# Graph layer and mixture of experts: a tenth counted unit in the first gather pass, counts in two banks

## The edit

Units go from 9 to 10, so that 140 tiles are counted and 702 fetched in pass 1. From a point behind the last kept root block on, the counts of a part alternate between banks 4 and 6. The plan lets three counts instead of two stand beside one tile and may run ahead of TensorE's slot by 2.0 us in place of 0.6. At the end of the pass, the clearings of the node rows (in the layout that pass 2 uses for its sums) go from VectorE to ScalarE; the groups behind the pass share one degree, divisor and inverse; the last three H rows have places of their own; VectorE reads the last block numbers ahead, in one go. ScalarE's order behind the pass is changed to match.

```diff
-UD, UN = 14, 9
+UD, UN = 14, 10
...
+                elif kind == "empty":
+                    blocks = part_blocks(n % NQ)
+                    e.wait_ge(s_dense, products_to(n))
+                    cleared = by_block[:, blocks[0]:blocks[-1] + 1, W1:W2]
+                    e.activation(cleared, cleared, ACT.Copy, scale=0.0).then_inc(s_even, 1)
...
-            e.activation(spread[n % 2][:, 0:w], ps[4][:, 0:w], ACT.Copy).then_inc(s_spread, 1)
+            e.activation(spread[n % 2][:, 0:w], ps[count_bank[n]][:, 0:w], ACT.Copy).then_inc(s_spread, 1)
...
+        def h_row(r):
+
+            if r >= NB - 3:
+                return (late[:, 0:D], late[:, D:2 * D], bias_all)[r - NB + 3]
+            return pre[:, r % PR, :]
...
                 if i == 0:
-                    if n == 0:
+                    before = [m for m in range(n) if count_bank[m] == count_bank[n]]
+                    if before:
+                        e.wait_ge(s_spread, before[-1] + 1)
+                    elif count_bank[n] == 6:
+                        e.wait_ge(s_rA, 1 + NB)
+                    else:
                         e.wait_ge(s_list, CC)
-                    else:
-                        e.wait_ge(s_spread, n)
...
-            elif kind == "empty":
-                blocks = part_blocks(q)
-                e.wait_ge(s_dense, products_to(n))
-                e.memset(by_block[:, blocks[0]:blocks[-1] + 1, W1:W2], 0.0).then_inc(s_v, 1)
-                v.up()
...
-        PE_SLOT, MM, COUNT, TURN, ROOT = 1.25, 0.44, 0.23, 0.14, 0.5
-        BY_SLOT, FROM_Z, OVER = 2, 30, 0.6
+        count_bank = {}
+        PE_SLOT, MM, COUNT, TURN, ROOT = 1.25, 0.43, 0.22, 0.13, 0.5
+        BY_SLOT, FROM_Z, OVER = 3, 30, 2.0
+        PLACES_AHEAD = 12
...
-                            after = [("move", n - 1, 1)] if n else []
+                            if queue[0][2] == 0:
+                                two = n and g > max(kept_slots) + 2
+                                count_bank[n] = 10 - count_bank[n - 1] if two else 4
+                            before = [m for m in range(n) if count_bank[m] == count_bank[n]]
+                            after = [("move", before[-1], 1)] if before else []
...
-                                dense_dve.setdefault(g + 2, []).append(("empty", n))
+                                dense_act.append((g + 2, "empty", n))
...
+                if i == 0 and s == NSTEPS[0] - PLACES_AHEAD:
+                    dve_root_places(h_after[0][2] if len(h_after[0]) > 2 else h_groups[h_after[0][0]][0], NB)
...
-                h_after += stages
+                h_after += stages if ranks[0] <= last_whole + 1 else stages[3:]
...
+            halves = [("half", r) for ranks in behind for r in ranks]
             for k, ranks in enumerate(behind):
+                if 2 <= k and ranks[0] < NB - 3:
+                    act_order.extend(("half", r) for r in behind[k - 2])
+                    halves = halves[len(behind[k - 2]):]
                 act_order.extend(("relu", r) for r in ranks)
-                if k:
-                    act_order.extend(("half", r) for r in behind[k - 1])
-            act_order.extend(("half", r) for r in behind[-1])
+            act_order.extend(halves)
...
+            if stage != "sum" and b0 > last_whole:
+                z = NB
...
-                    if g >= 2:
+                    if 2 <= g and b0 < NB - 3:
                         e.wait_ge(s_hout[g % 2], h_written(g - 2))
                         e.wait_ge(s_half, h_groups[g - 2][-1] + 1)
```

More of the change, by code:

```diff
@@ L326, in gnn_moe_kernel @@
         per_edge = stats[:, :, :].rearrange("p b s -> p (b s)")
-        assert 2 * DT + 2 * UD <= NB * 6
+        assert 2 * DT <= NB * 6 and 2 * UD <= 2 * NB
         col_of_edge, digit_of_edge = (per_edge[:, i * DT:(i + 1) * DT] for i in range(2))
-        col_in_part = [per_edge[:, 2 * DT + i * UD:2 * DT + (i + 1) * UD] for i in range(2)]
+        per_part = mv[:, :, :].rearrange("p b s -> p (b s)")
+        col_in_part = [per_part[:, i * UD:(i + 1) * UD] for i in range(2)]
         z_again = by_block[:, :, W1:W1 + D]
@@ L530, in gnn_moe_kernel @@
         s_pad = sem("route_constants_set")
-        s_even = sem("half_width_tables_made")
+        s_even = sem("z_emptied_and_half_width_tables_made")
         s_b3 = sem("biases_turned_and_spread_by_pe")
@@ L1464, in act_odd_part @@
             e.activation(odd_part, odd_part, ACT.Copy, bias=-ROUND).then_inc(s_odd, 1)
+        def h_row(r):
+            if r >= NB - 3:
+                return (late[:, 0:D], late[:, D:2 * D], bias_all)[r - NB + 3]
+            return pre[:, r % PR, :]
         def act_h(e, b):
-            row = pre[:, b % PR, :]
+            row = h_row(b)
             e.wait_ge(s_pre, b + 1)
@@ L1472, in act_half @@
             e.wait_ge(s_h, b + 1)
-            e.activation(by_block[:, b, 0:D], pre[:, b % PR, :], ACT.Copy, scale=deg[:, b:b + 1]).then_inc(s_half, 1)
+            e.activation(by_block[:, b, 0:D], h_row(b), ACT.Copy, scale=deg[:, b:b + 1]).then_inc(s_half, 1)
         def act_pass_2(e):
@@ L1558, in pe_dense @@
                     e.wait_ge(s_odd_col, k + 1)
-                e.matmul(ps[4][:, 0:w], lane_hots[:, i, :], col_hots[k % NC][:, 0:w], start=(i == 0),
+                e.matmul(ps[count_bank[n]][:, 0:w], lane_hots[:, i, :], col_hots[k % NC][:, 0:w], start=(i == 0),
                          stop=(i == UD - 1)).then_inc(s_counts, 1)
@@ L1645, in plan_dense @@
             slot, made_at, busy = {}, [], 0.0
+            kept_slots = [g for s, (g, _, _) in enumerate(all_steps[0]) if s in kept_at]
             for g in range(NTG):
@@ L1698, in plan_dense @@
             assert not any(waiting.values()) and max(dense_dve) < NTG, {k: len(q) for k, q in waiting.items()}
+            assert set(count_bank.values()) == {4, 6}
         def place_group(t, u):
@@ L1729, in dve_pass @@
                 e.wait_ge(s_half, NB)
-                e.wait_ge(s_v, v.n)
+                e.wait_ge(s_even, NQ)
             else:
@@ L1857, in gnn_moe_kernel, with dve_root_places @@
         node_flat = node[:, :, :].rearrange("p b d -> p (b d)")
+        roots_at = {}
+        def dve_root_places(a, z):
+            _, places = nc.values_load_multi_w_load_instructions(
+                perm[0:1, a:z], engines=[mybir.EngineType.DVE], min_val=0,
+                max_val=(NB - 1) * D, skip_runtime_bounds_check_because="a block's number is below NB")
+            roots_at.update(zip(range(a, z), places))
         def dve_h(e, g, stage, r=None):
             b0, z = h_groups[g][0], h_groups[g][-1] + 1
+            if stage != "sum" and b0 > last_whole:
+                z = NB
             if stage == "degree":
@@ L1882, in dve_h @@
                     e.wait_ge(s_v, v.n)
-                    if g >= 2:
+                    if 2 <= g and b0 < NB - 3:
                         e.wait_ge(s_hout[g % 2], h_written(g - 2))
                         e.wait_ge(s_half, h_groups[g - 2][-1] + 1)
-                root = nc.values_load(perm[0:1, r:r + 1], engines=[mybir.EngineType.DVE], min_val=0,
-                                      max_val=(NB - 1) * D, skip_runtime_bounds_check_because="a block's number is below NB")
-                e.scalar_tensor_tensor(pre[:, r % PR, :], by_block[:, r, 0:D], rden[:, r:r + 1],
+                if r not in roots_at:
+                    dve_root_places(r, h_groups[g][-1] + 1)
+                root = roots_at[r]
+                e.scalar_tensor_tensor(h_row(r), by_block[:, r, 0:D], rden[:, r:r + 1],
                                        node_flat[:, bass.ds(root, D)], ALU.mult, ALU.add).then_inc(s_pre, 1)
@@ L1910, in sp_h @@
                 g = [r in ranks for ranks in h_groups].index(True)
-                e.dma_start(rows_of(h_table, place), pre[:, r % PR, :]).then_inc(s_hout[g % 2], 16)
+                e.dma_start(rows_of(h_table, place), h_row(r)).then_inc(s_hout[g % 2], 16)
         plan, span_of, span_no = [], {}, {}
@@ L2540, in dve_tiles @@
             if (s, q) == (0, 0):
-                e.wait_ge(s_even, 3)
+                e.wait_ge(s_even, NQ + 3)
                 e.wait_ge(s_pad, 1)
```

## The computation

```python
edge_index = jnp.stack([src, dst])          # 106,250 edges, 6,250 nodes, D = 256
x = x + gnn(layernorm(x), edge_index, W_root, W_neigh, b)
x = x + ffn(layernorm(x))                   # 6 experts, the best 2 of each token

def gnn(X, edge_index, W_root, W_neigh, b):
    row, col = edge_index
    denom = maximum(segment_sum(ones, row), 1)[:, None]
    neigh_mean = segment_sum(X[col], row) / denom       # pass 1
    H = relu(X @ W_root + neigh_mean @ W_neigh + b)
    diffs = abs(H[row] - H[col]) ** 2
    return tanh(segment_sum(diffs, row) / denom)        # pass 2
```

## Where the time went without the edit

| | before |
|---|---|
| median of three runs | 2717.03 us |
| profiled execution, time | 2721.44 us |
| profiled execution, span | 2719.7 us |
| TensorE busy | 2377.5 us (87%) |
| VectorE busy | 2133.6 us (78%) |
| ScalarE busy | 1518.1 us (56%) |
| GpSimd busy | 1902.4 us (70%) |
| granted TensorE clock, mean | 0.933 |

### Its profile

The page is one execution under the profiler, slowest core; times in us unless marked ns, Lnnn a source line. Parts: engine busy times, 40 slices in busy tenths (PEclk is TensorE's granted clock), DMA queues, the critical chain, the costliest instruction groups (busy, mean ns, idle before and its releaser), DMA issues.

```text
span 2719.7 us, 40104 instructions
## 1 busy us (share of the span) xinstructions
PE 2377.5 (87%) x10428; PEld 1420.9 (52%) x10428; DVE 2133.6 (78%) x5855; ACT 1518.1 (56%) x3459; POOL 1902.4 (70%) x1895
## 2 busy tenths in 40 slices
PE   6677599999888898885999999999999988899996
PEld 4465366666655565553333333333333333499996
DVE  8999578777777777785788888888888898655466
ACT  7799367676787777783333333333333333465553
POOL 2378677767767777674777777777777777767772
PEclk8599699999999999997989998989999999999998
DMA  4244533333433333333544344343434444332356
GB/s 133 96 133 105 165 105 105 98 95 101 123 105 106 106 98 110 103 105 113 161 118 126 112 128 118 112 125 118 128 113 126 120 122 124 96 108 91 99 193 205
DMA packets 173408, 322.95 MB, mean 119 GB/s; under 512 B 43404, under 2 KB 112888, under 8 KB 172926
## 3 DMA queue, kind: packets, MB, share of 16 engines
q0 software_dynamic: 94176, 232.64, 29.8%
q1 hardware_dynamic: 76702, 85.65, 9.5%
q10 hardware_dynamic: 2304, 2.10, 0.2%
HBM read 269.84 MB, written 40.96 MB: 114 GB/s over the span
## 4 chain that ended last, share of the span: by engine, by line
PE 48%; DVE 21%; issue 10%; ACT 9%; DMA 7%; POOL 3%; DVEq 2%; SPq 0%; ACTq 0%; POOLq 0%
PE ps L1502 24%; DVE big L1775 9%; PE ps L1582 6%; PE ps L2768 6%; DMA arena<-h_table,graph 5%; PE ps L1559 4%; PE ps L2750 3%; POOL arena L1417 3%; DVE graph L1767 2%; ACT arena L1453 2%; ACT big L886 2%; PE ps L1787 1%; DVEq L1720 1%; ACT sixth L1453 1%; ACT arena L1462 1%
## 5 line engine op out<-in xcount | busy, mean ns | idle before, releaser
L1502 PE MATMUL ps<-arena,graph 128*128 128x512 f32 (+3 forms) x3704 | 1422.6, 537 | 162.6 <-DVE graph L1767 151.2
L1775 DVE TENSOR_TENSOR big<-ps,big 128x512 f32 (+1 forms) x1852 | 1044.7, 564 | 109.8 <-PE ps L1502 79.0
L1502 PEld LDWEIGHTS ps<-arena,graph 128*128 128x128 f32 (+1 forms) x3704 | 614.7, 195 | 849.5 <-DVE graph L1767 587.4
L1417 POOL DMA_INDIRECT arena<-h_table,graph x842 | 816.0, 969 | 285.6 <-issue 139.7
L1417 POOL DMA_INDIRECT arena<-xn_table,graph x716 | 687.0, 959 | 278.7 <-PE ps L1502 139.0
L1481 ACT ACTIVATE arena<-arena 128x256 f32<-128x256 f32 x842 | 347.8, 416 | 670.2 <-DMA arena<-h_table,graph 640.7
L1767 DVE TENSOR_SCALAR graph<-iota,graph 128x128 f32<-128x128 f32 x1558 | 471.1, 302 | 167.5 <-ACT arena L1481 114.9
L1582 PE MATMUL ps<-big,arena 128*128 128x258 f32 x882 | 251.9, 386 | 0.0
L1453 ACT ACTIVATE arena<-late,stats 128x512 f16<-128x512 f16 (+1 forms) x294 | 195.1, 663 | 84.9 <-DVE stats L1601 73.9
L1559 PE MATMUL ps<-arena 128*128 128x512 f16 (+1 forms) x588 | 179.2, 362 | 39.9 <-ACT arena L1445 20.7
L1456 ACT ACTIVATE arena<-arena,ones 128x512 f16<-128x512 f16 (+1 forms) x294 | 198.7, 676 | 9.5
(11 more groups left out here) (388 smaller groups left out, 2759.5 us busy)
## 6 DMA issues: line engine op xcount, KB each, us to landing
arena<-h_table,graph POOLq DMA_INDIRECT x842, 2.7
big<-y_by_token SPq DMA_DIRECT2D x48, 256.0 KB, 4.3
arena<-xn_table,graph POOLq DMA_INDIRECT x716, 2.8
big<-graph SPq DMA_DIRECT2D x10, 848.0 KB
h_table<-late SPq DMA_DIRECT2D x49, 128.0 KB
late<-h_table SPq DMA_DIRECT2D x49, 128.0 KB
xn_table<-late SPq DMA_DIRECT2D x12, 512.0 KB, 2.8
big<-xn_table SPq DMA_DIRECT2D x6, 1024.0 KB, 7.8
```

What stands on the lines that cost most here:

```text
L1417: e.indirect_dma_start(out=row, out_offset=None, in_=table, in_offset=bass.IndirectOffsetOnAxis(ap=idx[:, t:t + 1], axis=0)).then_inc(s_ro ...
L1502: e.matmul(out_, hot[part, g % HOTS, :], moving, start=True, stop=True).then_inc(s_sum[i], 1)
L1775: e.tensor_tensor(block, ps[a % n_banks][:, 0:width], block, ALU.add)._wait_ge(s_sum[i], a + 1).then_inc(s_add[i], 1)
```

## Forecast, written ahead of the run

GpSimd's row fetches were taken to bound the first pass, where the change acts. 2717 less 11 us (net fetching) less 5 us (end of the pass) gave 2701 us, 8 times in 10 between 2686 and 2715.

## Timing with the edit

The kernel now needs 3.3% more time.

The changed kernel takes 2807.76 us (median of four runs, 2801.68 to 2810.70), against 2717.75 us before (four runs): 1.0331 times, 95% interval 1.0315 to 1.0348. It is slower by 90 us, and the range of 2686 to 2715 us was missed. The two profiled executions differ by 80 us, as that of the kernel before took 2721.44 us and that of the changed kernel, its shortest, 2801.68 us.

What follows compares the result with a forecast made beforehand.

Steps and rivals of the forecast that it cites:

- GpSimd's fetches bound pass 1: First pass: 716 row fetches on GpSimd, 1.34 us each against 1.25 undisturbed, set its time; about 65 of 960 us lost.
- The gain of 18.8 us less fetching, 11 net: Pass 1: 14 fewer fetched tiles at 1.34 us save 18.8 us; 8 us given back, net 11 us.
- the prediction's own figure for the tenth unit: TensorE in pass 1: added counting matmuls, turns and products cost about 46 us, less 6 for the tiles removed.
- The second bank: Behind the kept blocks: removes most of TensorE's waits for ScalarE's copy of a count, 78.9 us in all before.
- The prediction's rival: Pass 1: ScalarE runs out with 65 us more columns, some 25 us of new waits; about 2726 us; slower given 0.11.
- The end of the pass: Between last addition and pass 2's first fetch: clearings leave VectorE, one shared division, fewer waits; 5 us gained.

## Looking back

### Why the prediction was wrong

- **That GpSimd's fetches bound pass 1 was wrong, and this step failed first.** The prediction read 1.34 us per fetch against a floor of 1.25 us as a fetch-bound pass with small losses. The pass is bound by TensorE as long as counted work lasts: its matmuls plus its waits in one queue. With 470 of the changed kernel's 490 products half as wide and nothing else changed, the counted work ended 72 us sooner and the kernel took 2732.6 us in place of 2807.8. The kernel before shows it too: GpSimd waited 139 us for TensorE in its pass 1, and 274 us in the changed kernel. And when only the plan's constants were changed in the kernel before, 112 fewer fetched tiles stood beside the counted work, 48 us of TensorE at 0.43 us each, and the stretch of counted work got 49 us shorter. TensorE's busy share in the stretch of counted work hardly moves (89.4% before, 88.7% after, 840.62 of 948 us), while fetches fall from 75 to 64 in 100 us between 700 and 900 us. The remaining tenth is waiting that stays, and the sum took it as room for about 40 us of added matmuls.
- **The main cause of the 90 us is the new constants of the plan, which the prediction did not price.** The lead went from 0.6 to 2.0 us, three counts instead of two may stand beside a tile, and the costs are 0.01 us lower. They let the counted work stand denser, so that on a full TensorE each fetch takes 1.5 us beside it (880 us for 588 fetches with the new constants alone, 661 before), and it is over beside fetched tile 658 of 702 in place of 710 of 716. What follows goes at 1.25 us a fetch (48 in 60 us), with ScalarE nearly idle (2.8 of these 60 us). With only the plan's constants changed in the kernel before, the counted work ended 53 us sooner, at 1205.3 us, the last fetch started 88 us later, at 1338.9 us, and the kernel took 2810.6 us, against 2716.7 without. Which of the constants does most was not timed; worked through in the kernel's code, the lead moves the last product most, alone from tile 710 to 627 (lower costs 676, three counts 691). With the change complete but the plan's constants of before and nine units, it took 2719.6 us. The Trainium skill, "Perfetto Trace Analysis", section "Optimization Strategy", says that interleaving stretches in which different engines are the most contended may improve performance. The runs agree: the new constants took apart two kinds of work that had been interleaved, and that cost 94 us.
- **The gain of 18.8 us less fetching, 11 net, was wrong in sign.** Time per fetch is no saving where TensorE sets the pace. With ten units and a plan by which the counted work ends beside tile 696, the kernel took 2767.8 us, 51 us over the one before: the prediction's own figure for the tenth unit, 46 us of TensorE less 6 for the tiles removed, belonged whole in the sum as a loss, and some 10 us of waits with it. Between the first and the last product TensorE was busy for 42.3 us more than before (850.4 against 808.1) and idle for 10.7 us more. Nine units under that same plan were not run, so it is by this sum that the 51 us are put down to the tenth unit. With the constants of the change this cost doesn't show: nine units took 2812.0 us and ten 2807.8 us, as the tenth unit's work goes into time in which the fetches would have run alone. The two costs don't add. But they belong together: with the old constants the plan finds no place for 61 of the ten units' 490 products.
- **The second bank was expected to remove most of the 78.9 us of waits for ScalarE's copy of a count.** It removed next to nothing: 72.2 us are left in the changed kernel. With nine units and the old constants the second bank left 76.3 of 78.9 us, and with nine units and the new ones the wait was longer with it (62.8 us against 45.0). The bank was not what was short. In the changed kernel the first counting matmul of a part, though two banks take turns, still started 0.05 us after the copy of the part before last had ended (959.95 us), because that copy came late. In the kernel's code a copy waits until the products of the part two before it are done, as it writes into one of two buffers; and on ScalarE it can stand behind another step that waits for products (74.0 us in the pass; the copies themselves waited 11.7 us for them). How much of the late copies is due to each is not shown. Only 30.9 of the 78.9 us had stopped matmuls; the rest were weight loads.
- **The prediction's rival, ScalarE running out of time and holding TensorE's queue, was off too.** It gave 2726 us and had the right sign. But with ScalarE's ReLU on the odd columns cut from 512 columns to 64, which made ScalarE busy for 153 us less, the kernel took 2766.3 us, a gain of 41.5. It acts through TensorE's waits (25.7 + 10.9 us for this operation in the changed kernel, 7.4 + 4.3 us with it shortened, both from 320 to 1200 us), not through its own rate. By the Trainium skill, "TensorE: Matmul & The Clock Gate", section "Step-by-step: what each phase is for", matmuls stay in program order and only weight loads are pulled ahead. By that rule a matmul whose column isn't ready holds the fetched tiles' matmuls behind it; the waits of 25.7 and 10.9 us in the trace agree.
- **The end of the pass was mis-sized.** From the last addition to pass 2's first fetch it took 12.7 us in place of 16.2, a gain of 3.5 where 5 were taken. The waits on VectorE went, as forecast, but then SyncE issues eleven stores at 0.8 us each once the last rows come all at one time. With the change complete but nine units and the old constants it took 13.4 us, and the time was 1.0011 of that before (0.9999 to 1.0022), so no gain is shown in the whole time.

Where the changed kernel's 90.8 us up to the last fetch lie, in the profiles: the last product is 41.5 us later (1299.9 against 1258.4), and the last fetch starts 41.9 us behind it and not 7.4 us ahead of it, 49.3 us more. From the last fetch to the first of pass 2 it then takes 10.4 us less, which leaves the 80.4 us between the two profiles. Of these 10.4 us, 3.5 are the gain behind the last addition. The other 6.9 lie ahead of it: the last fetched tile is added 5.2 us after its fetch starts and not 12.2. Nearly all of this comes from the counted work being over by then, as with the new end of the pass, nine units and the old constants it still took 11.4 us.

### What to carry to other kernels

Where two streams of work share an engine that is full beside one of them, the one with a floor of its own (here 1.25 us a fetch) should end last by as little as possible: look at where the other stream ends, not at whether it fits. Before a saving per step is booked, check that the step's own engine sets its pace. Here TensorE's busy share from 320 to 1200 us stayed within 88.7 to 90.0% in the six kernels that leave nothing out, while the fetches in that time went from 662 down to 587: a hint that GpSimd didn't set the pace. Halving the products then showed that TensorE did. A plan's lead, its costs and its amount of work are separate changes and are to be timed one by one.

### What the runs showed of the hardware

Halving the columns of an fp32 product (258 to 129) shortened its record from 381 to 275 ns and a pair in the chain from about 0.43 to 0.22 us: chains of ten records took 2.18 us at full width and 1.12 us at half. Over 470 products that is 99 us, yet the stretch got only 72 us shorter; the waits for VectorE's one-hots (28.6 to 34.7 us) and for ScalarE's columns (36.6 to 42.6 us, both 320 to 1200 us) grew by 12 us. So of the 27 us that are missing, 12 are seen as longer waits for the engines that feed TensorE; where the other 15 went is open.

In the stretch of lone fetches the granted clock was 0.66 (1240 to 1300 us, with only the plan's constants changed), against 0.98 while the counted work lasted, and GpSimd still kept 48 fetches in 60 us. So TensorE was granted the lower of its two levels, 1.2 GHz, for a good part of that time, with 49.13 of the 60 us busy, and it cost no fetch.
